# A scan's output sums: four of eight token tiles through ScalarE, summed on TensorE and GpSimd

**Profile.** One profiled execution on the slowest core, in us unless ns is written; L12 is line 12 of the kernel. 1 busy time (PEld: TensorE's weight loads), 2 busy tenths in 40 slices (PEclk: granted clock), 3 DMA queues, 4 the chain that ended last, 5 costly groups with the idle time before them and its releaser, 6 DMA issues.

```text
span 690.2 us, 9275 instructions; the slowest of 8 cores (684.3 to 690.2 us)
## 1 busy us (share of the span) xinstructions
PE 524.4 (76%) x3666; PEld 343.7 (50%) x3666; DVE 481.1 (70%) x820; ACT 274.1 (40%) x341; POOL 270.5 (39%) x186
## 2 busy tenths in 40 slices
PE   3999068999989899997979456646745565698998
PEld 3846045555545576664433143434534343575476
DVE  4157249588888525568686999999999999965001
ACT  1222001334343468645676443333343334154410
POOL 1000031399998001001112787677777667001100
PEclk9999569699999999999995756765588777599999
DMA  8914684000000000000000101001100100000001
GB/s 224 304 50 152 177 250 135 3 2 3 1 4 2 3 2 2 3 0 1 2 1 32 60 31 62 31 30 47 46 31 31 61 30 1 0 1 0 1 15 47
DMA packets 19682, 32.45 MB, mean 47 GB/s; under 512 B 4051, under 2 KB 12755, under 8 KB 19635
## 3 DMA queue, kind: packets, MB, share of 16 engines
q1 hardware_dynamic: 18406, 30.73, 14.5%
q10 hardware_dynamic: 1232, 1.12, 0.5%
HBM read 24.25 MB, written 1.21 MB: 37 GB/s over the span
## 4 chain that ended last, share of the span: by engine, by line
PE 42%; DVE 29%; issue 14%; DMA 5%; ACT 5%; SPq 3%; POOL 0%; DVEq 0%; POOLq 0%; ACTq 0%
DVE arena L1312 10%; DVE arena L1324 9%; PE PS L1553 5%; PE PS L1510 5%; DVE slots L1149 4%; PE PS L1797 4%; PE PS L1807 4%; PE PS L1523 3%; DMA arena<-arena 3%; SPq L511 2%; PE PS L1383 2%; PE PS L1782 2%; DMA arena<-in_WqT 2%; PE PS L1424 2%; PE PS L1657 2%
## 5 line engine op out<-in xcount | busy, mean ns | idle before, releaser
L1757 PE MATMUL PS<-ident,arena 128*128 128x128 f32 x512 | 101.8, 364 | 95.3 <-DVE arena L1324 68.7
L719 POOL TENSOR_TENSOR arena<-arena 128x1024 f32<-128x1024 f32 x64 | 151.6, 2371 | 56.3 <-DVE arena L1324 52.8
L1757 PEld LDWEIGHTS PS<-ident,arena 128*128 128x128 f32 x512 | 82.4, 189 | 127.6 <-DVE arena L1324 59.7
L1324 DVE TENSOR_TENSOR_SCAN arena<-PS,arena 128x1024 f32<-128x1024 f32 x64 | 145.1, 2272 | 0.0
L1149 DVE TENSOR_REDUCE slots<-PS 128x1 f32<-128x512 f32 (+1 forms) x192 | 98.6, 553 | 43.0 <-PE PS L1513 30.3
L918 ACT ACTIVATE PS<-arena,a_neg 128x1024 f32<-128x1024 f32 x64 | 71.5, 1117 | 87.6 <-DVE arena L1324 87.0
L893 ACT ACTIVATE arena<-PS 128x1024 f32<-128x1024 f32 x72 | 73.6, 1024 | 76.6 <-PE PS L1523 56.0
L1312 DVE SCALAR_TENSOR_TENSOR arena<-PS,c_t,arena 128x512 f32<-128x512 f32 x112 | 77.8, 728 | 2.1 <-PE PS L1757 1.7
L1510 PE MATMUL PS<-arena 96*128 96x512 bf16 (+1 forms) x192 | 62.7, 350 | 6.2 <-DVE slots L1149 2.7
L1523 PE MATMUL PS<-arena 99*128 99x128 bf16 x576 | 58.0, 224 | 2.2 <-DMA arena<-n_pieces 1.9
L1553 PE MATMUL PS<-arena 128*32 128x128 f32 x1152 | 53.7, 284 | 0.0
(11 more groups left out here) (237 smaller groups left out, 857.4 us busy)
## 6 DMA issues: line engine op xcount, KB each, us to landing
arena<-b_d SPq DMA_DIRECT2D x16, 512.0 KB, 3.6
arena<-arena SPq DMA_DIRECT2D x24, 256.0 KB
z_first<-in_x SPq DMA_DIRECT2D x2, 512.0 KB, 8.0
arena<-in_WqT SPq DMA_DIRECT2D x1, 1024.0 KB, 12.2
arena<-in_WkT SPq DMA_DIRECT2D x1, 1024.0 KB, 15.1
w_in<-in_WvT SPq DMA_DIRECT2D x1, 1024.0 KB, 17.7
X<-in_L_ffn_W_expT SPq DMA_DIRECT2D x1, 1024.0 KB, 13.7
w_con<-in_L_ffn_W_con SPq DMA_DIRECT2D x1, 1024.0 KB, 9.9
```

Of the source, the lines that this page charges most:

```text
L719: u_ready.step(pool.tensor_tensor(u_r[n % URING], dtx[:, d], bb[(s + 1) % 2], ALU.mult))
L1324: h_ready.step(V.tensor_tensor_scan(h_r[n % HRING], a_psum[n % 2], u_r[n % URING], 0.0, ALU.mult, ALU.add))
L1757: last = tr(PS[:, TURN_BANKS[n % len(TURN_BANKS)], d * P:(d + 1) * P], h_r[(s * DTL + d) % HRING][:, i * P:(i + 1) * P], ident[:, :])
```

**Timings so far.**

| | before |
|---|---|
| time, median of 3 runs | 691.6 us (690.85 to 693.91) |
| the profiled execution: its time; span of its slowest core | 691.98 us; 690.2 us |
| spans of the eight cores | 684.3 to 690.2 us |
| busy over the whole span: TensorE; VectorE; ScalarE; GpSimd | 76%; 70%; 40%; 39% |
| busy from 420 to 600 us, in 180 us: TensorE; VectorE; ScalarE; GpSimd | 103.3; 180.0; 67.7; 119.4 us |
| TensorE's granted clock from 420 to 600 us | 0.73 of full speed |

**Reference program.**

```python
def _L1_attn_ref(x, W_in, conv_w, conv_b, A_log, D, W_x, W_dt, b_dt, W_out):
    ...
    dt = jax.nn.softplus(dt_r @ W_dt.T + b_dt)
    a_diag = -jnp.exp(A_log)
    def step(h, inp):
        dt_t, b_t, c_t, x_t = inp
        a_bar = jnp.exp(dt_t[:, :, None] * a_diag)
        h = a_bar * h + (dt_t * x_t)[:, :, None] * b_t[:, None, :]
        y = jnp.einsum('bds,bs->bd', h, c_t) + D * x_t
        return (h, y)
    ...
    return y * jax.nn.silu(z) @ W_out.T
```

**Modification.** Of the eight token tiles of a state VectorE keeps the four even ones, one after each scan of the next state. ScalarE scales the four odd ones, each behind an exponential and five tiles of scan later. Tiles 1 and 5 are summed by TensorE in two PSUM banks, tiles 3 and 7 are added to y in SBUF by GpSimd, two states behind its products. The transposes have two banks in place of three, even tiles in one and odd tiles in the other, and the ring of h has eight buffers in place of seven, the eighth in a tensor that is free by then.

```diff
--- before.py
+++ after.py
@@ -96,8 +96,9 @@
     J_PE = J - 6
 
 
-    HRING, URING, ABANKS, OUT_BANKS = 7, 4, (4, 6), (4, 5)
-    SCALED, TURN_BANKS, SUM_BANKS = (4,), (0, 1, 2), (3,)
+    HRING, URING, ABANKS, OUT_BANKS = 8, 4, (4, 6), (4, 5)
+    TURN_BANKS, SUM_BANKS = (0, 1), (2, 3)
+    ADDED, SUMMED, POOLED, BEHIND = (0, 2, 4, 6), (1, 5), (3, 7), DTL + 1
 
     Z_BANKS, Z_PLACE, Z_STEP = ((2, 3), (0, 1)), 90, 4
     XR = R + 2 * S
@@ -211,7 +212,8 @@
         z_places += [w_qk[:, :, :, :, :].rearrange("p k m n c -> p (k m n c)")[:, n * DI:(n + 1) * DI] for n in range(3)]
         z_tiles = z_places + [sin[:, n * DI:(n + 1) * DI] for n in range(2)]
 
-        scaled_t = [diag_w2[:, :, :].rearrange("p j c -> p (j c)")[:, n * DI:(n + 1) * DI] for n in range(len(SCALED))]
+        scaled_t = [diag_w2[:, :, :].rearrange("p j c -> p (j c)")[:, n * DI:(n + 1) * DI] for n in range(2)]
+        scaled_t += [z_first[:, n, :] for n in range(2)]
 
 
         path = cos[:, :].rearrange("p (f i) -> p f i", f=FT)
@@ -280,10 +282,10 @@
         yT = part(0, CT * T).rearrange("p (k t) -> p k t", k=CT)
 
 
-        h_r = [part(T * i, T) for i in range(HRING)]
-        bb = [part(T * (HRING + i), T) for i in range(2)]
+        h_r = [part(T * i, T) for i in range(HRING - 1)] + [cos[:, :]]
+        bb = [part(T * (HRING - 1 + i), T) for i in range(2)]
         xs = part(0, DTL * T).rearrange("p (d t) -> p d t", d=DTL)
-        at = T * (HRING + 2)
+        at = T * (HRING + 1)
         dt_t = part(at, DTL * T).rearrange("p (d t) -> p d t", d=DTL)
         dtx = part(at + DTL * T, DTL * T).rearrange("p (d t) -> p d t", d=DTL)
         y_s = part(at + 2 * DTL * T, NT * DI).rearrange("p (i d) -> p i d", i=NT)
@@ -400,9 +402,10 @@
         u_ready = count("u_ready", S * DTL)
         h_ready = count("h_ready", S * DTL)
         h_T = count("h_T", S * NT)
-        y_added = count("y_added", S * (NT - len(SCALED)))
-        y_scaled = count("y_scaled", S * len(SCALED))
-        y_summed = count("y_summed", S * len(SCALED))
+        y_added = count("y_added", S * len(ADDED))
+        y_scaled = count("y_scaled", S * DTL)
+        y_summed = count("y_summed", S * len(SUMMED))
+        y_pooled = count("y_pooled", S * len(POOLED))
         z_psum = count("z_psum", NT)
         z_kept = count("z_kept", NT)
         z_ready = count("z_ready", NT)
@@ -707,6 +710,19 @@
                 pool.wait_ge(dt_sum[h].sem, dt_sum[h].at(DTL))
 
 
+            def add_scaled(m):
+
+                s, i = m // DTL, 2 * (m % DTL) + 1
+                if i in POOLED:
+                    j = POOLED.index(i)
+                    pool.wait_ge(y_scaled.sem, y_scaled.at(m + 1))
+                    if s:
+                        done = (s - 1) * len(POOLED) + j + 1
+                        pool.wait_ge(y_pooled.sem, y_pooled.at(done))
+                    else:
+                        pool.wait_ge(d_read[i // TH].sem, d_read[i // TH].at(i % TH + 1))
+                    y_pooled.step(pool.tensor_tensor(y_s[:, i], y_s[:, i], scaled_t[m % DTL], ALU.add))
+
             for s in range(S):
                 pool.wait_ge(bb_in[s % 2].sem, bb_in[s % 2].at(s // 2 + 1))
                 for d in range(DTL):
@@ -717,8 +733,10 @@
                     if n >= URING:
                         pool.wait_ge(h_ready.sem, h_ready.at(n - URING + 1))
                     u_ready.step(pool.tensor_tensor(u_r[n % URING], dtx[:, d], bb[(s + 1) % 2], ALU.mult))
-
-            pool.wait_ge(u_ready.sem, u_ready.at(S * DTL))
+                    if n >= 2 * DTL:
+                        add_scaled(n - 2 * DTL)
+            for m in range((S - 2) * DTL, S * DTL):
+                add_scaled(m)
 
 
             for h in range(NH):
@@ -896,14 +914,15 @@
             advance(parts, DONE - 1)
 
 
-            def scale_states(s, i):
-
-                n = s * len(SCALED) + SCALED.index(i)
+            def scale_states(m):
+
+                s, i = m // DTL, 2 * (m % DTL) + 1
                 wait(h_T, s * NT + i + 1)
-                if s:
-                    wait(y_summed, n - len(SCALED) + 1)
-                y_scaled.step(A(scaled_t[SCALED.index(i)], whole(TURN_BANKS[(s * NT + i) % len(TURN_BANKS)]), ACT.Copy,
-                                scale=c_t[:, i, s:s + 1]))
+                if s and i in SUMMED:
+                    wait(y_summed, (s - 1) * len(SUMMED) + SUMMED.index(i) + 1)
+                elif s:
+                    wait(y_pooled, (s - 1) * len(POOLED) + POOLED.index(i) + 1)
+                y_scaled.step(A(scaled_t[m % DTL], whole(TURN_BANKS[i % 2]), ACT.Copy, scale=c_t[:, i, s:s + 1]))
 
 
             act.wait_ge(ev("a_exp"), 2)
@@ -918,10 +937,10 @@
                     a_ready.step(A(a_psum[n % 2], dt_t[:, d], ACT.Exp, scale=a_neg[:, s:s + 1]))
                     if s == 0:
                         keep_z(TH + d)
-                    for i in SCALED:
-                        if s and i * DTL // NT == d:
-                            scale_states(s - 1, i)
-            scale_states(S - 1, SCALED[0])
+                    if n >= BEHIND:
+                        scale_states(n - BEHIND)
+            for m in range(S * DTL - BEHIND, S * DTL):
+                scale_states(m)
             act.wait_ge(a_ready.sem, a_ready.at(S * DTL))
             act.wait_ge(z_kept.sem, z_kept.at(NT))
 
@@ -929,9 +948,6 @@
             for i in range(NT + 1):
                 if i < NT:
                     z_ready.step(A(z_tiles[i], z_tiles[i], ACT.Silu))
-                if i == 1:
-                    for j in SCALED[1:]:
-                        scale_states(S - 1, j)
                 if i >= 1:
                     j = i - 1
                     act.wait_ge(ygT_psum.sem, ygT_psum.at(j + 1))
@@ -1301,15 +1317,13 @@
             advance(parts, DONE - 1)
 
 
-            ADDED = [i for i in range(NT) if i not in SCALED]
-
             def add_y(s, i):
 
                 n = s * len(ADDED) + ADDED.index(i)
                 wait(h_T, s * NT + i + 1)
                 if s:
                     wait(y_added, n - len(ADDED) + 1)
-                y_added.step(V.scalar_tensor_tensor(out=y_s[:, i], in0=whole(TURN_BANKS[(s * NT + i) % len(TURN_BANKS)]),
+                y_added.step(V.scalar_tensor_tensor(out=y_s[:, i], in0=whole(TURN_BANKS[i % 2]),
                                                     scalar=c_t[:, i, s:s + 1], in1=y_s[:, i],
                                                     op0=ALU.mult, op1=ALU.add))
 
@@ -1337,13 +1351,15 @@
                     add_y(S - 1, ADDED[i + AHEAD])
                 if i < NT:
                     wait(z_ready, i + 1)
-                    if i in SCALED:
-                        wait(y_summed, (S - 1) * len(SCALED) + SCALED.index(i) + 1)
+                    if i in SUMMED:
+                        wait(y_summed, (S - 1) * len(SUMMED) + SUMMED.index(i) + 1)
+                    elif i in POOLED:
+                        wait(y_pooled, (S - 1) * len(POOLED) + POOLED.index(i) + 1)
                     else:
                         wait(y_added, (S - 1) * len(ADDED) + ADDED.index(i) + 1)
                     if i >= 2:
                         wait(ygT_psum, i - 1)
-                    y = whole(SUM_BANKS[SCALED.index(i)]) if i in SCALED else y_s[:, i]
+                    y = whole(SUM_BANKS[SUMMED.index(i)]) if i in SUMMED else y_s[:, i]
                     yg_ready.step(V.tensor_tensor(yg[i % 2], y, z_tiles[i], ALU.mult))
                 if i >= 2:
                     add_residuals(0, i - 2, OUT_BANKS[i % 2])
@@ -1727,27 +1743,26 @@
 
             def sum_states(s, i):
 
-                n, bank = s * len(SCALED) + SCALED.index(i), SUM_BANKS[SCALED.index(i)]
+                bank = SUM_BANKS[SUMMED.index(i)]
                 if s == 0:
                     mm(whole(bank), ident[:, :], y_s[:, i], start=True, stop=False)
-                wait(y_scaled, n + 1)
-                y_summed.step(mm(whole(bank), ident[:, :], scaled_t[SCALED.index(i)], start=False, stop=(s == S - 1)))
+                wait(y_scaled, s * DTL + i // 2 + 1)
+                y_summed.step(mm(whole(bank), ident[:, :], scaled_t[i // 2], start=False, stop=(s == S - 1)))
 
             def turned_used(n):
 
                 s, i = divmod(n, NT)
-                before = len([x for x in SCALED if x < i])
-                if i in SCALED:
-                    wait(y_scaled, s * len(SCALED) + before + 1)
+                if i % 2:
+                    wait(y_scaled, s * DTL + i // 2 + 1)
                 else:
-                    wait(y_added, s * (NT - len(SCALED)) + i - before + 1)
+                    wait(y_added, s * len(ADDED) + i // 2 + 1)
 
 
             for s in range(S):
                 wait(h_ready, (s + 1) * DTL)
                 for i in range(NT):
                     n = s * NT + i
-                    if s and i in SCALED:
+                    if s and i in SUMMED:
                         sum_states(s - 1, i)
                     if n == 0:
```

(2 more changed lines are left out.)

**Forecast.** The prediction took VectorE's scans and adds to bound the scan stage, with GpSimd slightly slowest after the change. Its terms, 27 - 2 - 3 = 22 us gained, gave 669 us, range 661 to 681.

**Effect.** Faster: a run takes 3.7% less time than it did.

The change takes the kernel from 692.6 us (median of 4 runs, 690.85 to 693.91) to 666.9 us (median of 4, 666.43 to 667.72), a ratio of 0.963 with a 95% interval of 0.9603 to 0.9656. The forecast was 669 us in a range of 661 to 681.

What follows compares the result with a forecast made beforehand.

Steps and rivals of the forecast that it cites:

- The gain per state: In the scan stage, VectorE's time per state falls from 13.4 to 11.4 us as three of seven adds leave: 2.0 us.
- GpSimd as the new limit: In the scan stage, GpSimd at 11.8 us per state becomes slowest: 24 us gained over 15 states against VectorE's 30; 27 taken.
- Hand-overs: In the scan stage, 2 us lost between engines, as four engines run within tenths of each other's deadlines.
- The end of the stage: From last scan to end of last scaling: 9.9 us in place of 6.5, so 3 us given back.
- The sum: Whole kernel: 27 us gained, less 2 for hand-overs and 3 at the stage's end, makes 22 us.
- The way to be slower: With two transpose banks, tile pairs wait for scalings behind exponentials: 14.6 us per state, about 713 us; slower overall 0.08.

**Why the prediction was right, and where its terms were off.**

**The cause.** VectorE set the pace of the scan stage before (207.5 us busy of 207.5), and the change takes three of its seven adds per state away. Before the last scan that is 103 - 59 = 44 adds of 0.66 us, 29 us; the stage became 27.3 us shorter, and the time went from 692.6 to 666.9 us. It is shown by dose: with two adds per state given back to VectorE, and the ring, the banks and TensorE's sums as changed, the stage took 197.6 us, and between the three kernels each add is worth 0.65 to 0.66 us.

**The gain per state was right.** Forecast were 2.0 us, from 13.4 to 11.4 us; measured is a state of 11.36 us.

**GpSimd as the new limit: right as a limit, wrong in the sum.** The forecast named GpSimd as the slowest engine after the change, at 11.8 us per state against VectorE's 11.4, and took 3 us off the 30 us for that. GpSimd's state is 11.70 us, 0.34 us longer than VectorE's, but it cost nothing: its products had a lead of 6.5 us at the tenth and still 2.5 us at the last, and no scan started less than 1.9 us after its product's end. A slower engine with a buffer ahead of it costs only what its lead doesn't cover, and 15 states of 0.34 us are 5 us. That it is the next limit was shown by two runs. With one more of VectorE's adds per state left out altogether the stage shortened by 2.8 us in place of 9.7, and in its last third most scans started 0.09 us after the product that they need; with all four scaled tiles added on GpSimd (14.1 us per state) it took 211.0 us, longer than the 207.5 us before the change, and the kernel 699.1 us. So relieving VectorE more would have brought next to nothing with GpSimd's work as it is, and GpSimd can't take over both tiles that TensorE sums.

**Hand-overs.** Forecast at 2 us; VectorE waited 1.5 us in the stage, 1.0 for transposes and 0.5 for an exponential. Together with the point above the stage was forecast to shorten by 25 us, and it shortened by 27.3.

**The end of the stage: the right order of work, at the wrong clock and without its waits.** The forecast gave back 3 us after the last scan (9.9 us until ScalarE is free, in place of 6.5). It took TensorE's part, eight tiles and two sums, at 0.92 us each, 9.2 us in all, as four tiles had run there before the change, at a granted clock of 0.50 (1.2 GHz), and put no wait between them. It was 8.1 us, 1.6 us given back: up to the last tile TensorE was busy 5.9 us, at 1.00 (2.4 GHz), and waited 1.5 us, half of it at the start, for the add behind the last scan to leave a bank. So two errors, 3.3 us of work too much and 1.5 us of waits left out, partly cancelled, which is luck. Before that stretch TensorE had been busy 4.99 of 5.00 us at 0.50, and then 3.81 of 5.60 us at 0.90. The level wasn't the same everywhere: in the same execution five cores took 8.1 us there at 1.00 and three took 9.8 us at 0.83, and with one add of VectorE left out the stretch began at 0.50, after 3.05 busy of 5.80 us at 0.97, and took 10.4 us. So this end is worth some 8 to 10 us by the level that it meets.

**The sum.** 25 - 3 = 22 us were forecast, 27.3 - 1.6 = 25.7 us came in the two stretches, and the spans differ by 25.1 us. The two errors, 2.3 and 1.4 us, had the same sign. The gain was thus 3.7 us larger than forecast, but the time only 2.1 us under the forecast 669: the kernel before took 692.6 us in this series, where the forecast had set out from 691.6, and its sum was rounded down.

**The way to be slower didn't come, but a neighbour of it lay near.** The forecast feared that with two transpose banks each pair of tiles would wait for a scaling behind an exponential (713 us). VectorE's waits of 1.5 us show that it doesn't. What the forecast didn't weigh was the ring: with seven of the eight buffers in use each state's fourth scan waited 1.5 us for the last transposes, the stage took 203.4 us and the kernel 688.5 us. The eighth buffer alone thus decides over some 22 us of the change's gain, though in the kernel before VectorE never waited for its ring of seven.

**What to carry to other kernels.**

Where one engine has no idle time in a stage, count its instructions there and price the change by those that leave; then write the period of every other engine and what it has in store, for an engine that is slower by a few per cent costs nothing as long as its lead lasts, and its whole difference once that is gone. When a stage gets shorter, look again at each ring and bank that was just long enough: the consumer's time to read it hasn't shrunk. A chain of waits that runs along an engine, or a wait that names one, is checked by the ends of all that the instruction waited for: here the chain ran along GpSimd where no scan waited for it, and with all four scaled tiles added on GpSimd the waits for it carried ScalarE's name.

**What the runs showed of the hardware.**

VectorE and GpSimd, both full, hardly slowed each other in the scan stage: a scan took 2.272 us on average before and 2.281 us after, and a product of GpSimd 2.36 us before and 2.35 us after. In the kernel before, where GpSimd still had pauses, 5 of VectorE's adds in the stage fell wholly into them and took 0.73 us on average, and 43 that ran wholly beside a product took 0.74 us. Just ahead of the stage they did collide. VectorE's product of two operands in SBUF took 0.69 us with GpSimd idle and 2.71 us beside a product of GpSimd, ending 0.55 us after it (kernel after):

```profile
380.71 0.69 DVE L1291 TENSOR_TENSOR arena<-arena 128x512 f32<-128x512 f32 x1
...
388.26 2.65 POOL L735 TENSOR_TENSOR arena<-arena 128x1024 f32<-128x1024 f32 x1 [0.69 <-DVE arena L1291]
388.75 2.71 DVE L1291 TENSOR_TENSOR arena<-arena 128x512 f32<-128x512 f32 x1
```

In the stage each of VectorE's scans and adds reads one of its large operands from PSUM. The Trainium skill, "SBUF — State Buffer", section "Who interferes with whom", states both sides: a VectorE instruction with two inputs in SBUF contends with a GpSimd instruction that reads SBUF, and one with at most one such input, outside VectorE's two-port modes, doesn't. The rows agree with it: 2.71 us in place of 0.69 for the first kind, 0.74 us beside GpSimd and 0.73 us without it for the second. The Trainium skill, "Perfetto Trace Analysis", section "Optimizing Scalar/DVE Operations", warns that moving work between VectorE and GpSimd might not help, because they share a port. In this case it did: with two of the adds per state on GpSimd the stage took 180.2 us, with both on VectorE 197.6 us. That it helped because VectorE's side reads PSUM is inferred from the rows above; no run here has these adds with all operands in SBUF.
